# Two projection blocks of the last attention, its second weight third and its rotation tables moved into the expert stage ahead of it

### What is the reference?

```python
x = x + _L1_attn_a_ref(_layernorm(x), ...)
x = x + _L1_ffn_ref(_layernorm(x), ...)      # top 2 of 8 low-rank experts beside a base projection
x = x + _L1_attn_b_ref(_layernorm(x), ...)   # 32 heads of 16
x = x + _L1_ffn_ref(_layernorm(x), ...)

def _L1_attn_b_ref(hidden_states, qkv_w, qkv_b, out_w, out_b):
    qkv = hidden_states @ qkv_w + qkv_b
    q, k, v = jnp.split(qkv, 3, axis=-1)
    ...
    q, k = _rope(q, cos, sin), _rope(k, cos, sin)
    scores = jnp.einsum('bqhd,bkhd->bhqk', q, k) * scale
    scores = scores + (1.0 - causal) * MASK_VAL
    ctx = jnp.einsum('bhqk,bkhd->bqhd', softmax(scores), v).reshape(b, s, e)
    return ctx @ out_w + out_b
```

### Which lines change?

Ahead of the border, in the expert stage: ScalarE (in the loop's turn t = 6) and GpSimd split the first weight third into `ahead_hi` and `ahead_lo`; TensorE projects blocks 0 and 1 of the last attention in four pieces behind the transposes 4 to 7; the rotation tables and the second weight third are loaded. To have PSUM banks for that, the stage's two norms and its narrow projection use halves of the attention's four `by_query` banks. In the attention: blocks 2 to 15 remain, projections alternate over four banks (two before), the second third is split in turns 1, 2, 3, 4 (before 1, 2, 4, 6), and GpSimd clears the value tiles one by one behind its first eight rotations (before in one piece at the start).

```diff
@@ ffn1_chain
+            by_tile = lambda bank: bank.rearrange("p (k t) -> p k t", k=KT)
+            ahead = [m.by_query[i][:, 0, :] for i in range(2)]
+            first, proj = Norm(n, "first", 0, [by_tile(ahead[0])]), ahead[1]
+            second = Norm(n, "second", 0, [by_tile(m.by_query[i][:, 1, :]) for i in range(2)])
...
                 m.prefetch(sp, 0, ..., d["c1_w"][0]...)
+                sp.wait_ge(s_walo, 1)
+                sp.wait_ge(s_wblo, 1)
+                m.prefetch(sp, 1, m.pre[1][:, :], d["c1_rope"].rearrange("p a b t -> p (a b t)"))
+                sp.wait_ge(s_nlo, KT)
+                m.prefetch(sp, 0, m.pre[0][:, :].rearrange("p (k o) -> p k o", k=KT),
+                           d["c1_w"][1].rearrange("(k p) o -> p k o", p=P))
...
+            if not project:
+                for k in range(KT):
+                    pool.wait_ge(s_nhi, k + 1)
+                    pool.tensor_tensor(m.ahead_lo[:, k, :], by_k(m.pre[0][:, :])[:, k, :],
+                                       m.ahead_hi[:, k, :].bitcast(F32), ALU.subtract).then_inc(s_nlo, 1)
...
+                if t == 6 and not project:
+                    act.wait_ge(m.s_pre[0], filled[0] + 16)
+                    for k in range(KT):
+                        act.activation(m.ahead_hi[:, k, :], by_k(m.pre[0][:, :])[:, k, :], ACT.Copy).then_inc(s_nhi, 1)
...
+            def project_ahead(i, parts):
+                pe.wait_ge(second.s_lo, QT)
+                if i == 0:
+                    pe.wait_ge(first.s_lo, TILES)
+                else:
+                    pe.wait_ge(s_routed, TILES)
+                for k in parts:
+                    pe.wait_ge(s_nlo, k + 1)
+                    mm3(pe, ahead[i], pair(m.ahead_hi, m.ahead_lo, slice(None), k, bass.ts(i, P)),
+                        pair(m.xnT_hi, m.xnT_lo, slice(None), k, slice(0, SEQ)), start=k == 0, stop=k == KT - 1)
...
                 for t in range(4, TILES):
                     second.turn(pe, m, t)
+                    project_ahead((t - 4) // 2, range(2) if t % 2 == 0 else range(2, KT))
@@ attn1b_block
-    SPLIT_SECOND, SPLIT_THIRD, SPLIT_THIRD_LO = (1, 2, 4, 6), (9, 10, 11, 12), (10, 11, 13, 14)
+    SPLIT_SECOND, SPLIT_THIRD, SPLIT_THIRD_LO = (1, 2, 3, 4), (9, 10, 11, 12), (10, 11, 13, 14)
...
-        proj = [by_query[0][:, 0, :], by_query[1][:, 0, :]]
+        proj = [by_query[0][:, 0, :], by_query[1][:, 0, :], by_query[0][:, 1, :], by_query[1][:, 1, :]]
...
-            sp.dma_start(rope[:, :, :, :], d["c1_rope"]).then_inc(s_rope, 16)
...
-            load_weights(1)
...
-            pool.memset(negmax[:, :, :, :, :], 0.0).then_inc(s_zero, 1)
-            pool.memset(values[:, :, :, HD:2 * HD], 0.0).then_inc(s_zero, 1)
-            pool.wait_ge(s_zero, 2)
-            pool.memset(values[:, :, :, HD:HD + 1], 1.0).then_inc(s_zero, 1)
+            def clear_values(t):
+                pool.memset(values[:, t, :, HD + 1:2 * HD], 0.0).then_inc(s_zero, 1)
...
             for i in range(NB):
                 times_sin(i)
...
+                if i < TILES:
+                    clear_values(i)
+            pool.memset(values[:, :, :, HD:HD + 1], 1.0).then_inc(s_zero, 1)
+            pool.memset(negmax[:, :, :, :, :], 0.0).then_inc(s_zero, 1)
...
-            for k in range(KT):
-                weights_hi(0, k)
...
-            for k in range(KT):
-                weights_lo(0, k)
...
-                if i >= 2:
-                    pe.wait_ge(s_cos, i - 1)
+                if i >= NP:
+                    pe.wait_ge(s_cos, i - NP + 1)
...
-            for i in range(NB):
+            for i in range(EARLY, NB):
                 project(i)
```

More of the change, by code:

```diff
@@ L486, in ffn1_chain @@
                 n.sem(k) for k in ("p_whi", "p_wlo", "p_turned", "p_hi", "p_lo", "p_y", "p_x", "w", "stored")]
[L487 to L490, removed]
+        if project:
+            first, proj = Norm(n, "first", 1), n.ps("proj", [P, DIM])
+        else:
[3 more added lines that the diff above has]
+            second = Norm(n, "second", 0, [by_tile(m.by_query[i][:, 1, :]) for i in range(2)])
+            s_nhi, s_nlo = n.sem("ahead_hi"), n.sem("ahead_lo")
         turned = n.ps("turned", [P, HALF, P])
@@ L3000, in attn1b_block @@
     filled = list(m.pre_count)
-    RAWS, PARTS = 4, 4
-    SPLIT_SECOND, SPLIT_THIRD, SPLIT_THIRD_LO = (1, 2, 4, 6), (9, 10, 11, 12), (10, 11, 13, 14)
+    RAWS, PARTS, EARLY = 4, 4, 2
+    SPLIT_SECOND, SPLIT_THIRD, SPLIT_THIRD_LO = (1, 2, 3, 4), (9, 10, 11, 12), (10, 11, 13, 14)
     blocks = [(kind, 2 * half_heads + part, b) for kind in range(KINDS) for half_heads in range(2)
@@ L3013, in attn1b_block @@
             w_in = m.pre[0][:, :].rearrange("p (k o) -> p k o", k=KT)
-            w_hi, w_lo = take_sb("w_hi", [P, 2, KT, DIM], F32R), take_sb("w_lo", [P, 2, KT, DIM], F32R)
+            w_hi = [m.ahead_hi, take_sb("w_hi", [P, KT, DIM], F32R)]
+            w_lo = [m.ahead_lo, take_sb("w_lo", [P, KT, DIM], F32R)]
             raw, by_sin = take_sb("raw", [P, RAWS, SEQ]), take_sb("by_sin", [P, 2, SEQ])
@@ L3019, in attn1b_block @@
         o_sb = n.sb("o_sb", [P, 2, QT, P])
-        n.sb("rest_of_first", [P, 8, DIM])
         rope = m.pre[1][:, :].rearrange("p (a b t) -> p a b t", a=2, b=2)
@@ L3029, in attn1b_block @@
         recip = n.sb("recip", [P, 2, QT, G])
-        by_query = [n.ps(f"by_query{i}", [P, 2, SEQ]) for i in range(2)]
+        by_query = m.by_query
         by_key = [n.ps(f"by_key{i}", [P, SEQ]) for i in range(2)]
         aux, out = n.ps("aux", [P, QT, P]), n.ps("out", [P, QT, P])
-        proj = [by_query[0][:, 0, :], by_query[1][:, 0, :]]
+        proj = [by_query[0][:, 0, :], by_query[1][:, 0, :], by_query[0][:, 1, :], by_query[1][:, 1, :]]
+        NP = len(proj)
         s_out_bias, s_biased = n.sem("out_bias"), n.sem("biased")
@@ L3036, in attn1b_block @@
         s_wlo_v = n.sem("wlo_values")
-        s_rope, s_late = n.sem("rope"), n.sem("late")
+        s_late = n.sem("late")
         s_proj, s_raw, s_cos, s_sin, s_turned, s_hi, s_lo, s_v = [
@@ L3069, in load_weights @@
             def load_weights(third):
-                sp.wait_ge(s_wlo, KT * third)
+                sp.wait_ge(s_wlo, KT * (third - 1))
                 sp.dma_start(w_in[:, :, :], d["c1_w"][third].rearrange("(k p) o -> p k o", p=P)).then_inc(s_w, 16)
@@ L3091, in _ @@
                 sp.wait_ge(loaded, LOADED)
-            sp.wait_ge(s_whi, 3 * KT)
+            sp.wait_ge(s_whi, 2 * KT)
             sp.wait_ge(s_wlo_v, KT)
@@ L3121, in split_value_weights @@
             def split_value_weights(k):
-                pool.wait_ge(s_whi, KT * 2 + k + 1)
-                pool.tensor_tensor(w_lo[:, 0, k, :], w_in[:, k, :], w_hi[:, 0, k, :].bitcast(F32),
+                pool.wait_ge(s_whi, KT + k + 1)
+                pool.tensor_tensor(w_lo[0][:, k, :], w_in[:, k, :], w_hi[0][:, k, :].bitcast(F32),
                                    ALU.subtract).then_inc(s_wlo_v, 1)
@@ L3138, in load @@
                             loaded[step % 3], 16)
-            pool.wait_ge(s_rope, 16)
+            m.wait_pre(pool, 1, filled)
             for i in range(NB):
@@ L3172, in weights_hi @@
             def weights_hi(third, k):
-                if third == 0:
+                if third == 1:
                     m.wait_pre(act, 0, filled)
                 else:
[L3176 to L3179, removed]
+                    act.wait_ge(s_w, 16)
+                    act.wait_ge(s_proj, BLOCKS_OF_KIND - EARLY)
+                act.activation(w_hi[third % 2][:, k, :], w_in[:, k, :], ACT.Copy).then_inc(s_whi, 1)
             def take(i):
                 kind, mt, b = blocks[i]
-                act.wait_ge(s_proj, i + 1)
+                if i >= EARLY:
+                    act.wait_ge(s_proj, i + 1 - EARLY)
                 if i >= RAWS:
                     act.wait_ge(s_sin, i - RAWS + 1)
-                act.activation(raw[:, i % RAWS, :], proj[i % 2], ACT.Identity,
+                act.activation(raw[:, i % RAWS, :], proj[i % NP], ACT.Identity,
                                bias=bias_col[:, kind * KT + mt:kind * KT + mt + 1]).then_inc(s_raw, 1)
@@ L3236, in weights_lo @@
             def weights_lo(third, k):
-                dve.wait_ge(s_whi, KT * third + k + 1)
-                dve.tensor_tensor(w_lo[:, third, k, :], w_in[:, k, :], w_hi[:, third, k, :].bitcast(F32),
+                dve.wait_ge(s_whi, KT * (third - 1) + k + 1)
+                dve.tensor_tensor(w_lo[third][:, k, :], w_in[:, k, :], w_hi[third][:, k, :].bitcast(F32),
                                   ALU.subtract).then_inc(s_wlo, 1)
@@ L3245, in times_cos @@
                     dve.wait_ge(s_lo, turned_block(i - 4) + 1)
-                dve.scalar_tensor_tensor(turned[i % 4], proj[i % 2], bias_col[:, kind * KT + mt:kind * KT + mt + 1],
+                dve.scalar_tensor_tensor(turned[i % 4], proj[i % NP], bias_col[:, kind * KT + mt:kind * KT + mt + 1],
```

(38 more changed lines are left out.)

### What did one profiled run look like?

One profiled execution on the slowest core, in us unless ns is written; L12 is line 12 of the kernel. 1 busy time (PEld: TensorE's weight loads), 2 busy tenths in 40 slices (PEclk: granted clock), 3 DMA queues, 4 the chain that ended last, 5 costly groups with the idle time before them and its releaser, 6 DMA issues. The chain is left out here.

```text
span 2237.0 us, 33244 instructions
## 1 busy us (share of the span) xinstructions
PE 2062.7 (92%) x11536; PEld 1473.3 (66%) x11536; DVE 1390.2 (62%) x2513; ACT 1164.5 (52%) x2691; POOL 826.6 (37%) x1000
## 2 busy tenths in 40 slices
PE   5999987998999999999987779999999986999988
PEld 3333345787888888888865656777777664744457
DVE  5788564636666666666654646666666555667756
ACT  4667643236556566566553545555555533445553
POOL 0000100225455455456340145545554421647611
PEclk9899978999999999999998889999999997989999
DMA  3000013580121121111011254344333201753301
GB/s 118 1 1 1 1 36 119 153 280 10 48 67 39 48 67 39 48 59 46 29 38 46 78 125 104 90 109 114 93 90 85 68 26 46 207 93 72 71 25 38
DMA packets 95731, 158.09 MB, mean 71 GB/s; under 512 B 12063, under 2 KB 33567, under 8 KB 93390
## 3 DMA queue, kind: packets, MB, share of 16 engines
q1 hardware_dynamic: 85774, 134.19, 21.3%
q0 software_dynamic: 9792, 21.77, 4.1%
HBM read 90.91 MB, written 31.46 MB: 55 GB/s over the span
## 5 line engine op out<-in xcount | busy, mean ns | idle before, releaser
L2539 POOL TENSOR_TENSOR attn1a_probs<-attn1a_probs,attn1a_recip 128x128 f32<-128x128 f32 (+3 forms) x256 | 179.2, 721 | 233.3 <-DVE attn1a_recip L2722 232.6
L1889 POOL TENSOR_TENSOR attn0b_probs<-attn0b_probs,attn0b_recip 128x128 f32<-128x128 f32 (+3 forms) x256 | 196.4, 788 | 185.1 <-DVE attn0b_recip L2133 185.0
L2593 ACT ACTIVATE attn1a_probs<-attn1a_scores,attn1a_negmax 128x128 f32<-128x128 f32 (+3 forms) x256 | 132.8, 524 | 173.9 <-DVE attn1a_negmax L2708 172.7
L1993 ACT ACTIVATE attn0b_probs<-attn0b_scores,attn0b_negmax 128x128 f32<-128x128 f32 (+3 forms) x256 | 133.0, 525 | 122.4 <-DVE attn0b_negmax L2126 121.9
L1440 DVE TENSOR_REDUCE attn0a_negmax<-attn0a_by_query 128x2 f32<-128x1024 f32 x128 | 151.9, 1218 | 11.6 <-PE attn0a_by_query L1557 11.6
L2708 DVE TENSOR_REDUCE attn1a_negmax<-attn1a_scores 128x2 f32<-128x256 f32 (+3 forms) x128 | 105.4, 824 | 69.2 <-PE attn1a_scores L2913 69.2
L1882 POOL TENSOR_TENSOR attn0b_q_cos<-attn0b_q_cos,attn0b_q_swap 128x512 f32<-128x512 f32 x64 | 84.3, 1316 | 159.3 <-DVE attn0b_q_swap L2115 159.3
L2001 ACT ACTIVATE attn0b_probsT_hi<-attn0b_turned 128x256 fp32r<-128x256 f32 (+3 forms) x128 | 90.2, 704 | 88.2 <-PE attn0b_turned L2277 86.6
L2126 DVE TENSOR_REDUCE attn0b_negmax<-attn0b_scores 128x2 f32<-128x256 f32 (+3 forms) x128 | 105.0, 820 | 47.1 <-PE attn0b_scores L2266 47.1
L2925 PE MATMUL attn1a_turned<-ident_f,attn1a_probs 128*128 128x128 f32 x640 | 116.1, 280 | 8.8 <-DVE attn1a_probsT L2716 7.5
L2112 DVE TENSOR_TENSOR attn0b_q_cos<-attn0b_aux,attn0b_cos_q 128x512 f32<-128x512 f32 x60 | 41.5, 692 | 115.8 <-ACT attn0b_q_swap L2014 115.8
(11 more groups left out here) (522 smaller groups left out, 6194.8 us busy)
## 6 DMA issues: line engine op xcount, KB each, us to landing
pre<-in_b_o SPq DMA_DIRECT2D x16, 1024.0 KB, 5.5
attn1a_qT<-attn1a_stage SPq DMA_DIRECT2D x128, 128.0 KB, 3.2
attn1a_qT<-attn1a_stage SPq DMA_DIRECT2D x64, 256.0 KB, 3.9
attn0b_vals<-attn0b_v_out SPq DMA_DIRECT2D x16, 512.0 KB, 4.1
attn0b_keys<-attn0b_part SPq DMA_DIRECT2D x32, 256.0 KB, 4.2
pre<-in_b_q SPq DMA_DIRECT2D x8, 1024.0 KB, 7.6
attn0b_kT<-attn0b_keys SPq DMA_DIRECT2D x64, 128.0 KB, 2.9
pre<-in_b_kv SPq DMA_DIRECT2D x5, 1024.0 KB, 5.8
```

The costliest lines, as they stand in the source:

```text
L1889: pool.tensor_tensor(x, x, recip[:, r % DEEP, e:e + 1].broadcast_to([P, (qt + 1) * P]), ALU.mult).then_inc(s_scaled, 1)
L1993: act.activation(probs[:, r % DEEP, e, 0:width], scores[r % 2][:, e, 0:width], ACT.Exp, bias=negmax[:, r % 2, e:e + 1], accum_out=sums[:, ...
L2539: pool.tensor_tensor(x, x, recip[:, r % DEEP, e:e + 1].broadcast_to([P, (qt + 1) * P]), ALU.mult).then_inc(s_scaled, 1)
L2593: act.activation(probs[:, r % DEEP, e, 0:width], scores[r % 2][:, e, 0:width], ACT.Exp, bias=negmax[:, r % 2, e:e + 1], accum_out=sums[:, ...
```

### How long did it take before?

| | us |
|---|---|
| median of 3 runs | 2238.99 (2236.58 to 2243.6) |
| the profiled execution, own time | 2239.15 |
| its span in the profile | 2237.0 |
| TensorE (PE) busy | 2062.7 (92%) |
| VectorE (DVE) busy | 1390.2 (62%) |
| ScalarE (ACT) busy | 1164.5 (52%) |
| GpSimd (POOL) busy | 826.6 (37%) |

### Faster or slower?

The kernel needs nearly the same time, 0.35% less.

| | before | after |
|---|---|---|
| median of 7 runs, us | 2238.99 (2235.91 to 2243.60) | 2229.33 (2226.65 to 2232.86) |
| profiled execution, own time | 2239.15 | 2229.33 |
| its span | 2237.0 | 2227.5 |

The ratio of the times is 0.9965 with a 95% interval of 0.9953 to 0.9977: 7.8 us faster, between 5.1 and 10.5.

A forecast was written before the change was run, and what follows sets the result against it. TensorE was taken as the bound; 5.6 us of matmuls, 1.4 of splitting and 1.6 of clock make 8.6 us, or 5.1 without the clock, weighted 7.2: 2231.8 us, 8 times in 10 between 2228.5 and 2235.8.

The forecast's parts named there:

- The third block starts 5.1 to 8.6 us earlier, 7.2 weighted: At the border: third block begins 8.6 us earlier if added matmuls raise the clock, else 5.1; weighted 7.2.
- two cases: At the border: clock raised beforehand, somewhat over half, 8.6 us; or not, tail ends 1.9 us later, 5.1 left.
- the 1.6 us: Attention's start: 24 matmuls at 0.23 us fall 1.6 us short of 7.22, if clock is raised; somewhat over half.
- All behind starts earlier as a whole, since TensorE hardly pauses there: From third block to first scores and beyond: everything moves earlier by the full gain, 7.2 us weighted, transfers included.
- Slower if GpSimd's clears held up the rotations: Attention's rotations: 5.0 us of clears on an unmoved chain hold first scores until 1964.8; 2241 us, chance 0.04.
- Nothing lost in the expert stage: Expert stage: the forecast had no term for the first weight third's split there, so no loss was counted.

### Why the time came out as forecast, and why part of the forecast was wrong

The forecast was 2231.8 us, 7.2 less than before; measured were 2229.33, and by the ratio of runs 7.8 less (5.1 to 10.5). The main cause of that is what was forecast: 24 matmuls of 0.23 us left a stretch that TensorE bounds and were done while it waited for the norm. With the two blocks alone put back into the attention the kernel took 2237.39 us against 2236.15 of the one before, ratio 1.001 (0.9996 to 1.0024), and the stretch from the expert stage's first routing copy to the first scores went from 138.6 back to 143.5 us (144.1 before). (A routing copy is ScalarE's copy of the router's result.) The blocks are worth 4.9 us there, or 4.5 counted from the stage's last normalisation; all the rest of the change, the earlier loads and the split taken from the border in the main, 0.6 us. By the two ratios of times the blocks would be worth some 10 us (an estimate, 1.001 over 0.9965); the distances of the traces (5.5 us less than before with the whole change, 0.6 less with the blocks put back) fall within the intervals of both times, near their edges, and the rest of the 10 us is not explained.

Point by point:

- *The third block starts 5.1 to 8.6 us earlier, 7.2 weighted.* Measured from the last subtraction of the tail it is 7.4: the 7.22 us of the two blocks and some 1.35 us of splitting at the border are gone, and 1.2 us of added matmuls behind the last subtraction came in. The forecast weighted two cases, one in which the added work raises the clock ahead of the border and one in which it does not and the last added matmuls lengthen the tail. They did not exclude each other. The clock did rise with the added work (granted clock 0.84 from 1880 to 1885 where it had been 0.50, and the attention's first matmuls 0.23 us apart), which gives the 1.6 us. But it was down again for the last six added matmuls (0.54 from 1885 to 1887), which ran at 0.42 us behind a pause of 2.3 us and ended 1.16 us behind the last subtraction. The Trainium skill, page "TensorE: Matmul & The Clock Gate", Part 1, has it that the array is throttled by default and activity releases it; this trace agrees, with 0.84 beside the added work and 0.50 without it. The 1.6 us is no sure gain: with the split of the first third held back and the same matmuls in the same order, the last added matmuls began at full clock (0.23 us apart) and the attention at half clock (0.43). Of four such traces three began at full clock.
- *All behind starts earlier as a whole, since TensorE hardly pauses there.* This is the step that failed. The first scores came only 6.1 us earlier against the last subtraction, not 7.4: TensorE waited 1.4 us for GpSimd's last piece of the value weights (the last weight third). Once it begins its projections 7 us sooner it is no longer alone in setting the pace; the rotations behind it are level with it. Four traces show that, of the changed kernel and of the ones with the values cleared in front, with the expert stage's split held back, and with the last added matmuls ahead of the last transpose: from the attention's first transfer issue to its first scores it was 64.0, 65.1, 64.4 and 64.6 us, though its first block took 2.9 us at full clock in the first two and 5.0 and 4.4 us at half clock in the others; the wait took up the difference (1.4, 1.5, none, 0.5 us). GpSimd had its last piece of the value weights done 42.9, 44.0, 43.3 and 43.5 us behind that issue, whichever way TensorE had begun. And with the second third split in turns 1, 2, 4 and 6 as before, TensorE stood 4.0 us for its last piece and that distance was 67.9. Links of the chain to this wait are seen in the timeline of the changed kernel:

```profile
1916.25 0.60 ACT L3225 ACTIVATE attn1b_part_hi<-attn1b_aux 128x512 fp32r<-128x512 f32 x1 [3.92 <-DMA attn1b_k_spread<-attn1b_part_lo]
...
1918.04 1.29 POOL L3146 TENSOR_TENSOR attn1b_by_sin<-attn1b_raw,pre 128x512 f32<-128x512 f32 x1 [2.73 <-ACT attn1b_raw L3218]
```

  ScalarE stands 3.9 us for a spread (the write of a rotated block to DRAM) to land, behind a stretch (1905 to 1915) where the DMA engines are busy 0.98 of the time, and GpSimd 2.7 us for ScalarE. Ahead of that VectorE has no slack: from 1895.05 to 1915.75 it is busy 20.36 of 20.70 us, and ScalarE stood 4.0 and 2.9 us for it, GpSimd 1.1 us twice. Its four pieces of the second third take 5.2 us there, where they took 2.7 with the two blocks put back. And the two blocks that are ready at the border are taken only 3.1 us behind the stage's first transfer issue, when the small load of the biases (`bias_col`), on which ScalarE stands, has landed; before, that load was hidden behind the first block's matmuls. That a load of the biases ahead of the border would shorten the chain was not tested. Which of these starts the delay stays open.
- *Slower if GpSimd's clears held up the rotations.* This asked for a chain of rotations that does not move, and the chain moved: GpSimd's last piece of the value weights was done 49.0 us behind the stage's first transfer issue before the change and 42.9 after it. TensorE does wait for GpSimd now, as said, but not for the clears: with the clears put in front in one piece its wait for the value weights was 1.5 us instead of 1.4.
- *Nothing lost in the expert stage.* The forecast had no term for the split of the first third there, and it costs 0.6 us in this trace, some 0.9 by the steadier distance between the last two routing copies (4.57 us before, 5.51 after, 4.56 with the split held back): four small operations of VectorE took 0.67 to 1.21 us where they had taken 0.16 to 0.19, beside GpSimd's subtractions. With the split held back until they are done, they took 0.16 to 0.19 again, and the stage 68.5 us, as before the change, where it had been 69.1.

The sum by the traces is thus -7.4 + 1.3 + 0.6 = -5.5 us up to the first scores. That is 1.7 us short of the forecast's 7.2, while the measured time is beyond it. Of the 9.5 us between the two profiled spans, 5.1 lie ahead of all changed code: the first routing copy, ahead of which all seven kernels are the same but for the PSUM banks that the expert stage's norm uses, starts anywhere from 1812.9 to 1818.6 us. So I take the gain to be nearer the lower end of the measured interval, which is argued, not shown. That the forecast met the time so well is in part luck.

### What carries over to other kernels?

Work for the bound engine that needs only what is ready pays when it is moved into that engine's pauses one stage earlier, here 4.5 to 4.9 us for matmuls that take 5.6 at full clock. Place it ahead of the last thing that the stage's end waits for rather than behind it: that took another 0.6 us off the distance in the one trace that was made. Then ask which chain was just behind the engine that was relieved, as it takes the next microsecond. When a difference is well under 1%, compare distances between two marks within each trace, not spans.

### What did the runs show of the hardware?

- Four of VectorE's six operations on 128x4 and 128x32 elements, with operands and result in SBUF, took 0.67 to 1.21 us beside GpSimd's 128x512 subtractions (1.28 us each), and 0.16 to 0.19 alone; the chain of the six went from 1.16 to 4.49 us. The Trainium skill, page "SBUF — State Buffer", section "Who interferes with whom", says that a VectorE instruction with two SBUF inputs contends with a GpSimd instruction that reads SBUF; the trace agrees for three of the four, which have two such inputs and took 0.98 to 1.21 us. The fourth, with one tensor as input, took 0.67; what stretched it is not shown. Nor are all with two inputs stretched: one took 0.18 us in both kernels. VectorE's 128x512 subtractions for the second third took 0.68 us each in the run with the blocks put back and 0.90 to 2.12 in the changed kernel, where they fell beside GpSimd's rotations.
- The same code ahead of the expert stage ended up to 5.7 us apart in seven traces (first routing copy at 1812.9 to 1818.6 us).
- The clock at the start of a stage was not settled by the code ahead of it. With the last six added matmuls moved ahead of the last transposes, four matmuls of the attention started at full clock and the next seven at half, behind 2.4 us without work. With the matmuls where the change has them, the last six ran at half clock and the attention began at full clock in three traces; in a fourth (the split held back) the clock fell during the last six, and the attention's matmuls were some 0.43 us apart for its first 4.8 us.
